# Two steps of the pending layer-norm ladder, not one, behind each tile of the first product

**Trace summary.** The page is one execution under the profiler, slowest core; times in us unless marked ns, Lnnn a source line. Parts: engine busy times, 40 slices in busy tenths (PEclk is TensorE's granted clock), DMA queues, the critical chain, the costliest instruction groups (busy, mean ns, idle before and its releaser), DMA issues.

```text
span 2465.9 us, 30354 instructions; the slowest of 8 cores (2416.8 to 2465.9 us)
## 1 busy us (share of the span) xinstructions
PE 1330.1 (54%) x9255; PEld 961.2 (39%) x9255; DVE 1118.4 (45%) x2440; ACT 869.4 (35%) x1552; POOL 130.1 (5%) x62
## 2 busy tenths in 40 slices
PE   6711110013007876866967964065568577586566
PEld 6711100012005764755856753043345344353332
DVE  1123233232312334334334333268787777787852
ACT  0023245443111122122222221064575574574551
POOL 0000000000250001001001011000000000000000
PEclk9965555556558988988989987587889788797788
DMA  5386687653243102101101001360110110101110
GB/s 129 100 247 213 187 242 234 226 179 107 68 145 52 39 23 48 39 29 54 40 22 44 14 30 43 122 195 5 27 52 18 35 49 20 36 27 27 43 35 26
DMA packets 132966, 201.69 MB, mean 82 GB/s; under 512 B 46184, under 2 KB 95465, under 8 KB 127624
## 3 DMA queue, kind: packets, MB, share of 16 engines
q1 hardware_dynamic: 114120, 144.92, 21.4%
q10 hardware_dynamic: 18688, 54.85, 6.2%
HBM read 152.52 MB, written 38.03 MB: 77 GB/s over the span
## 4 chain that ended last, share of the span: by engine, by line
PE 37%; DVE 21%; DMA 16%; ACT 13%; issue 7%; POOL 4%; SPq 2%; ACTq 1%; DVEq 1%; POOLq 0%
PE ps_a L261 17%; PE ps_o L261 8%; DVE pmax L1351 5%; PE ps_m L261 5%; DMA xgf<-xg_fm 4%; PE ps_g L261 3%; DMA w1q_hbm<-tb 2%; DMA w2q_hbm<-tb 2%; DVE sc_a L1120 2%; PE ps_pre L261 2%; ACT sc_a L1102 2%; DMA wtr<-W_B_T 2%; POOL xtm L907 2%; DVE hbuf L1325 2%; DVE xgl L598 1%
## 5 line engine op out<-in xcount | busy, mean ns | idle before, releaser
L261 PE MATMUL ps_m<-r1qg,w1q 128*128 128x258 bf16 (+2 forms) x2304 | 301.9, 275 | 90.6 <-DVE hbuf L1325 52.1
L261 PE MATMUL ps_o<-w2q,hq_b 128*128 128x512 bf16 (+1 forms) x1088 | 289.9, 400 | 43.2 <-DVE ps_s L1447 23.7
L261 PEld LDWEIGHTS ps_m<-r1qg,w1q 128*128 128x128 bf16 x2304 | 214.7, 102 | 192.4 <-issue 119.8
L1102 ACT ACTIVATE sc_a<-hbuf,s_convb,s_convw 128x256 f32<-128x256 f32 (+2 forms) x288 | 165.4, 574 | 327.7 <-DVE hbuf L1325 307.6
L261 PE MATMUL ps_g<-xgh,WG_hi 128*80 128x256 bf16 x128 | 51.4, 401 | 362.3 <-ACT xgh L594 362.3
L261 PE MATMUL ps_a<-pA_h,Win_hi 128*128 128x256 bf16 (+1 forms) x512 | 142.9, 279 | 168.8 <-ACT pA_h L753 138.9
L261 PE MATMUL ps_a<-pB_h,WD_hi 128*128 128x256 bf16 (+1 forms) x512 | 149.4, 292 | 110.5 <-ACT pB_h L779 91.4
L261 PEld LDWEIGHTS ps_g<-xgh,WG_hi 128*80 128x80 bf16 x128 | 22.6, 177 | 369.1 <-issue 366.6
L261 PEld LDWEIGHTS ps_o<-w2q,hq_b 128*128 128x128 bf16 (+1 forms) x1088 | 105.7, 100 | 142.7 <-issue 64.1
L261 PE MATMUL ps_a<-pB_l,WD_hi 128*128 128x256 bf16 (+1 forms) x512 | 148.8, 291 | 3.9 <-DVE pB_l L783 3.9
L261 PE MATMUL ps_a<-pB_h,WD_lo 128*128 128x256 bf16 (+1 forms) x512 | 148.7, 290 | 0.0
(11 more groups left out here) (199 smaller groups left out, 2371.4 us busy)
## 6 DMA issues: line engine op xcount, KB each, us to landing
twf<-w1t_f SPq DMA_DIRECT2D x32, 1024.0 KB, 15.1
twf<-w2t_f SPq DMA_DIRECT2D x64, 512.0 KB, 6.2
xgf<-xg_fm SPq DMA_DIRECT2D x16, 1024.0 KB, 12.7
wtr<-W_B_T SPq DMA_DIRECT2D x16, 512.0 KB, 4.1
w1q_hbm<-tb ACTq DMA_DIRECT2D x16, 512.0 KB, 8.1
w2q_hbm<-tb ACTq DMA_DIRECT2D x32, 256.0 KB, 4.6
xtm<-x_tm ACTq DMA_DIRECT2D x16, 512.0 KB, 3.5
r_hbm<-z_tm ACTq DMA_DIRECT2D x16, 512.0 KB, 2.6
```

The costliest lines, as they stand in the source:

```text
L261: PE.matmul(o, l, r, start=st, stop=sp),
L1102: A.activation(sc_as[mm_ % 2][:, 0:e], h[:, c0:c0 + e], AF.Identity, bias=s_convb[:, mm_:mm_ + 1], scale=s_convw[:, 32 + mm_:33 + mm_]),
```

**Starting point.**

- time of before, median of 2 runs: 2466.92 us (2453.92 to 2479.93)
- profiled execution, its own time: 2467.41 us
- its span, core 2, the slowest: 2465.9 us
- spans of the eight cores: 2416.8 to 2465.9 us
- mean granted TensorE clock, core 2: 0.772
- busy: TensorE, VectorE, ScalarE, GpSimd: 54%, 45%, 35%, 5%
- the stretch 980 to 1100 us: TensorE, VectorE, ScalarE, GpSimd busy: 94.42, 39.89, 28.05, 9.32 of 120 us

**Task.**

```python
xp = x @ W_in + b_in                      # first product
...                                       # gates and scan over positions give hs
y = jnp.tanh(hs @ C_mat + (xp @ W_D + b_D))   # second product
y = y @ W_out + b_out + xp                # third product
y = (y - mu) * jax.lax.rsqrt(var + LN_EPS) * gamma + beta
...
x = _layernorm(x + y)                     # then quantized per row for the feed-forward layer
```

**Change tried.** The pump behind each tile of the first product emits up to two steps of the pending ladder. The pump behind the tiles of the third product still emits one.

```diff
@@ attn_mm, loop over the tiles m of the first product @@
                 pB_l[:, m * AWM:m * AWM + w], xp_f[:, m * AWM:m * AWM + w],
                 pB_h[:, m * AWM:m * AWM + w]),
                  reads=(f"xpf{m}", f"pBh{m}"), writes=(f"pBl{m}",))
-            lpump(1)
+            lpump(2)
```

**Effect.** Change in run time: +2.8%.

| | before | after |
|---|---|---|
| median of the runs on one chip | 2455.23 us (10 runs) | 2526.35 us (11 runs) |
| ratio, 95% interval | | 1.028 (1.0246 to 1.0313) |
| span of the profiled execution, slowest core | 2465.9 us | 2524.7 us |
| spans of the eight cores, mean | 2437 us | 2513 us |

The kernel became 71 us slower, by the interval 60 to 77 us (0.0246 and 0.0313 of 2455). The busy times of VectorE and ScalarE hardly moved: 1118.4 us before and 1122.2 after, 869.4 and 871.0. That of TensorE rose from 1330.1 to 1353.1.

What follows compares the result with a forecast made beforehand. VectorE, not TensorE, was taken to bound the kernel where the change acts: 4.1 + 5.3 = 9.4 us a group, about 66 us over seven groups; 2467 + 66 makes 2533, likeliest put at 2530 us, range 2506 to 2546.

Steps and rivals of the forecast that it cites:

- The main cause: First product: VectorE, not TensorE, bounds the kernel there; three moved ladder steps delay the last pB_l by 9.4 us a group.
- About 66 us more: First product: step eight 4.1 us plus steps nine and ten 5.3 us, 9.4 us a group, over seven groups.
- The forecast of 2530 us: Whole kernel: 2467 + 66 makes 2533, likeliest case put at 2530 us; slower by over 2% had chance 0.83.
- The room that this frees is worth nothing: Second and third products: the VectorE time freed by the moved steps gains nothing; in the third, TensorE doesn't wait.
- The way to end not slower: xtm load, issued about 1 us sooner, lands clear of xb's: 34 us back, about 2499 us; within 2% had chance 0.15.

**Why the prediction was right.**

The figures below are of the trace's slowest core. A group's first product is counted from the last evacuation of the group before to its own last pB_l; an ordinary group is one of 1, 4, 5, 6 and 7 (numbered 0 to 7), and groups 2 and 3 are longer in every kernel.

**The main cause, right.** The prediction said that VectorE's order of work bounds the first product. The change put three more of the ladder's ten steps (eight, nine and ten) ahead of the evacuations of the first product's last tiles. VectorE runs its instructions in order, and TensorE's second product needs the last of those evacuations (pB_l of m = 7). The first product of an ordinary group went from 48.5 to 59.2 us, over seven groups 79.3 us, while the second and third products together stayed at 328 us. With only the eighth step moved ahead, the first products grew by 28.4 us (4.1 a group) and the kernel took 21.6 us more; with the seventh moved behind the last pB_l, which leaves six ahead of it and not seven, they shrank by 49.8 us and the kernel took 2402.8 us against 2451.5; with all ten ahead but the first four kept apart, the kernel took 2516.2 us. The time follows what stands ahead of the last pB_l. Steps nine and ten weren't moved alone; from the eighth alone to all ten ahead the first products grew by 41.5 us, 5.9 a group.

The Trainium skill, page "TensorE: Matmul & The Clock Gate", section "Architectural detail: the array is 16× 32×32, not 1× 128×128", says that the queues of VectorE and ScalarE are strictly first in, first out. By that rule a step of the ladder issued early holds up every evacuation behind it, and the traces agree: in group 3 after the change, TensorE had finished tile m = 5 at about 1059.2 us, but its evacuation starts at 1090.00, 0.07 us after the start of the ladder's last instruction (L1012, 1089.93).

**"About 66 us more", right, and a little short in the stage.** The prediction added 4.1 us for step eight and 5.3 us for steps nine and ten, 9.4 us for a group. The whole kernel took 71 us more. The first product alone grew by 10.7 us in an ordinary group and by about 13 in groups 2 and 3. In the trace after, step eight took 4.0 us and steps nine and ten 5.2, as forecast; the sum left out new idle time of VectorE in between. The largest piece is a wait of 0.83 us. The second half's first step overwrites z_tm (L869), and a store still reads the first half's z_tm from the same buffer. Before, an evacuation and its split came between the two; now L869 comes directly behind. The chain after shows the store on it (start us, duration us, what):

```profile
1063.56 2.61 DMA r_hbm<-z_tm
...
1066.48 1.25 DVE z_tm L869 x2
```

The rest are short gaps of 0.1 to 0.2 us each, in part where an evacuation used to run while VectorE's next step waited for ScalarE. The wait of 1.74 us for pB_h of m = 5, where ScalarE first converts q_b of step ten, isn't new: before, the first half's q_b caused the same wait at the same m, once in a group too. This split is read from the traces; no run isolated it.

**The forecast of 2530 us, within 4 us in part by luck.** It started from 2467 us, the median of two runs, and ten runs gave 2455; its increase of 63 us (66 by the sum) was 8 short. The two errors nearly cancel. The increase itself is what the argument forecast, and it lies within the measured 60 to 77 us.

**"The room that this frees is worth nothing", right.** Steps nine and ten left the third product and the eighth left the second. Both together took 328.3 us before and 328.2 after. In an ordinary group they take 46.9 us, of which VectorE is busy for 13.4 before and 7.2 after, and neither changes their length.

**The way to end not slower, an earlier xtm load, did not come.** The prediction gave it 34 us, 4.9 us for each of seven groups. That was too much even if it had come: only groups 2 and 3 have a long load before, and there VectorE waits 7.7 and 9.3 us for GpSimd's addition to xtm, against 4.9 in the other groups: 7 us more, both together. Its premise that this load and that of xb start together is wrong too. Before, in group 3, xb's load of 1 MB is issued at 1024.7 us and xtm's at 1032.58, when 0.48 MB of xb are still to be moved; after, they are issued at 1032.5 and 1038.20, with 0.83 MB still to be moved. In an ordinary group before, xb has landed 1.2 us before xtm's load is issued, and that takes 3.5 us; after, xtm's load is issued 1 us before xb lands and takes 4.2. So the earlier issue put more of the other load into xtm's time. In group 3 it came 3.7 us behind z_tm in place of 5.9, but took 11.37 us and not 8.38, and landed 0.75 us later relative to z_tm. That the overlap is the reason is read from these rows; why xb's load is slow in groups 2 and 3 wasn't looked for. In addition the evacuation of m = 1, which had run during that wait, now comes after it. With steps one and two joined alone, the first products of groups 2 and 3 grew by 3.0 us together, so this cost something and gave nothing.

**What stays open.** The stage grew by 79 us in the profiled executions, the whole time by 60 to 77. In the mean of the eight cores the profiled execution grew by 76.6 us: 79.4 in the first products, less 0.9 in the second and third and 2.5 in the part behind the products (from the first rowf, L1205, to the end, 879.7 and 877.2 us). Its slowest core grew by only 58.8. The part ahead of the first product ends at times that differ by up to 42 us between the cores of one execution (715.9 to 757.9 us before), and both before and after the slowest core is the one that starts the products last, not the one with the largest stage. No run was made to split the few microseconds that are left.

**What to carry to other kernels.**

When deferred work is threaded into a product, count what stands ahead of the last evacuation that the next product waits for. Here its duration, with all its waits on other engines, was added to the path, although VectorE is busy for only 45% of the time. Try the same work behind that evacuation, where the engine has time to spare: moving one step of 6.9 us across that point was worth about 49 us over seven groups. The share of busy time says nothing of this; the idle time ahead of the dependent matmuls and the engine's timeline do.

**What the runs showed of the hardware that wasn't expected.**

TensorE's busy time in the first product rose, although it ran the same matmuls. Windows of an ordinary group, first product and then second and third (busy us and count of each engine, then granted clock, DMA share, GB/s). Before:

```profile
1216.90:1265.20 48.30, 28.76 (x229) 22.27 (x229) 23.51 (x61) 9.73 (x19) 9.30 (x4) 0.80 0.21 61
1265.20:1312.10 46.90, 46.29 (x388) 37.10 (x387) 13.37 (x35) 12.74 (x29) 0.00 (x0) 0.95 0.05 18
```

After:

```profile
1248.20:1307.50 59.30, 31.39 (x229) 23.29 (x229) 30.22 (x77) 12.40 (x24) 9.29 (x4) 0.78 0.20 63
1307.50:1354.20 46.70, 46.15 (x387) 37.01 (x387) 7.22 (x17) 10.36 (x25) 0.00 (x0) 0.95 0.01 1
```

With the seventh step behind the last pB_l, the shortest first product:

```profile
1165.80:1207.90 42.10, 28.16 (x229) 22.24 (x229) 21.55 (x59) 9.72 (x19) 4.66 (x2) 0.89 0.19 58
1207.90:1254.80 46.90, 46.29 (x387) 37.05 (x387) 15.39 (x36) 12.78 (x29) 4.64 (x2) 0.95 0.08 29
```

The same 229 matmuls took 28.16, 28.76 and 31.39 us at a mean granted clock of 0.89, 0.80 and 0.78. One tile has most of the last difference. Before, the full tiles of this product that follow a wait (of 0.9 and 2.7 us) take 2.8 us each at a granted clock of 1.00. After, TensorE stands idle for 7.5 us ahead of tile m = 6, and the tile takes 5.2 us at 0.52, close to the lower of the clock's two levels (1.2 and not 2.4 GHz); m = 7 follows after 1.9 us of idle time and again takes 2.8 us at 1.00. This is why TensorE's waits grew by only 53 us while the stage grew by 79: its busy time on the page grew by 23 us.

It cost nothing of its own here. The slow tile ended at 1281.6 us and was evacuated only at 1304.5, behind the ladder; VectorE's timeline of this group has no wait for TensorE ahead of m = 1 to 7, before or after; and the second and third products ran at 0.95 in all three kernels. TensorE's mean matmul of the first product, 279 ns before and 296 after, would read as the cause of the loss to someone who looked at the page alone.
